# Attention probabilities as the stationary operand of the products with V, in a fused attention and recurrent kernel

### What is the reference?

```python
def attn(x, w_q, w_k, w_v, w_u, b_u):
    q, k, v = ((x @ w).reshape(bs, n, 16, 64) for w in (w_q, w_k, w_v))
    dot = einsum('bqhd,bkhd->bhqk', q / 8, k / 8)
    dot = where(causal, dot, -inf)
    att = softmax(dot, axis=-1)
    return einsum('bhqk,bkhd->bqhd', att, v).reshape(bs, n, 1024) @ w_u + b_u

def ffn(x, ...):                    # c: one state per position, x[t]: sequence t
    for t in range(16):
        f = sigmoid(x[t] @ wf.T + c @ uf.T + bf)
        i = sigmoid(x[t] @ wi.T + c @ ui.T + bi)
        g = tanh(x[t] @ wc.T + c @ uc.T + bc)
        c = f * c + i * g
    return tanh(x @ wo.T + c @ uo.T + bo)

x = x + layernorm(attn(layernorm(x)))
x = x + layernorm(ffn(layernorm(x)))
```

### Which lines change?

The operands of the products with V change places: 128 query columns of the probabilities are stationary, V with its column of ones (65 columns) is moving. The sums then stand with query rows on partitions, one block of 128 rows in each of two PSUM banks; products for a block are issued only while keys of it are alive (steps 0 to 7 for block 0, all 16 for block 1). Since whole blocks are read, the probabilities left of the living columns must be zero: the three `ex` buffers are cleared at the start, and from step 3 on the mask clears 48 more columns to the left. VectorE takes the reciprocals of the denominators and multiplies straight out of PSUM; ScalarE's copy, logarithm and exponential and the trip through `rd` go away. The result is stored by rows and transposed when it is loaded for `wu`.

```diff
-    masks_d = din("masks", [128, 64], BF16)
+    masks_d = din("masks", [128, 256], BF16)
-    rd = dint("rd", [64, 1024], BF16)
-    ofd = dint("ofd", [NB, 8, 128, 256], BF16)
+    ofd = dint("ofd", [NB, NQ, D], BF16)
...
@@ SyncE
-            def broadcast_row(a):
-                sp.wait_ge(s_rst, 16 * (a + 1))
-                if a > 0:
-                    sp.wait_ge(s_nrm, a)
-                sp.dma_start(out=rbt[0:64, :],
-                             in_=bass.AP(rd.tensor, rd.offset + 1024 * a, [[0, 64], [1, 1024]])
-                             ).then_inc(s_bc, 16)
             def store_nrm(a):
-                sp.wait_ge(s_nrm, a + 1)
                 b, n = divmod(a, 4)
-                dst = bass.AP(ofd.tensor, ofd.offset + 262144 * b + 65536 * n,
-                              [[256, 64], [16384, 4], [1, 256]])
-                sp.dma_start(out=dst, in_=sub3(nrm[0:64, :], 0, [256, 4], [1, 256])
-                             ).then_inc(s_nst, 16)
+                for blk in range(2):
+                    sp.wait_ge(s_nrm, 2 * a + blk + 1)
+                    sp.dma_start(out=ofd[b, 128 * blk:128 * (blk + 1), 256 * n:256 * (n + 1)],
+                                 in_=nrm[a % 2][blk]).then_inc(s_nst[a % 2], 16)
@@ load_of
-                sp.dma_start(out=sub3(oft[t % 2], 0, [256, 8], [1, 256]), in_=src
-                             ).then_inc(s_of[t % 2], 16)
+                for blk in range(2):
+                    sp.dma_start_transpose(out=sub3(oft[t % 2], 128 * blk, [256, 8], [1, 128]),
+                                           in_=ofd[t, 128 * blk:128 * (blk + 1), :]
+                                           ).then_inc(s_of[t % 2], 16)
...
-                if i == 6 and 1 <= a <= 64:
-                    broadcast_row(a - 1)
-                if i == 13 and 1 <= a <= 64:
+                if i == 4 and 1 <= a <= 64:
                     store_nrm(a - 1)
@@ GpSimd, setup
+            for i in range(NEX):
+                ms = gp.memset(ex[i], 0.0)
@@ VectorE
-            def normalize(a):
-                ve.wait_ge(s_bc, 16 * (a + 1))
-                ve.wait_ge(s_ave, a + 1)
-                if a > 0:
-                    ve.wait_ge(s_nst, 16 * a)
-                ve.tensor_mul(nrm[0:64, :], avs[0:64, :], rbt[0:64, :]).then_inc(s_nrm, 1)
+            def normalize(a, blk):
+                ve.wait_ge(s_av, 16 * a + (8 if blk == 0 else 16))
+                if a >= 2:
+                    ve.wait_ge(s_nst[a % 2], 32 * (a // 2))
+                r = rec[a % 2][blk]
+                chain(ve.reciprocal(sub3(r, 0, [1, 4], [1, 1]),
+                                    sub3(PB, 512 * blk + 64, [65, 4], [1, 1])))
+                chained()
+                ve.tensor_tensor(sub3(nrm[a % 2][blk], 0, [64, 4], [1, 64]),
+                                 sub3(PB, 512 * blk, [65, 4], [1, 64]),
+                                 sub3(r, 0, [1, 4], [0, 64]), ALU.mult).then_inc(s_nrm, 1)
...
                 if 0 <= A < KVS:
-                    diag = sub3(ex[A % NEX], 16 * i, [256, 4], [1, 16])
+                    zc = 48 if i >= 3 else 0
+                    diag = sub3(ex[A % NEX], 16 * i - zc, [256, 4], [1, 16 + zc])
                     ve.wait_ge(s_exp, A + 1)
-                    ve.tensor_tensor(diag, diag, sub3(mtab, 0, [16, 4], [1, 16]),
+                    ve.tensor_tensor(diag, diag, sub3(mtab, 48 - zc, [64, 4], [1, 16 + zc]),
                                      ALU.min).then_inc(s_msk, 1)
-                if 1 <= a <= 64 and i == 10:
-                    normalize(a - 1)
+                if 0 <= a < 64 and i == LAG + 8:
+                    normalize(a, 0)
+                if 1 <= a <= 64 and i == LAG:
+                    normalize(a - 1, 1)
@@ ScalarE
-                if i == LAG - 1 and 1 <= a <= 64:
-                    evac_av(a - 1)
-                if i == LAG and 1 <= a <= 64:
-                    row_ln(a - 1)
-                if i == LAG + 1 and 1 <= a <= 64:
-                    row_exp(a - 1)
@@ TensorE, av(A)
-                if i == 0 and a > 0:
-                    te.wait_ge(s_ave, a)
-                for hq in range(4):
-                    mm = te.matmul(PB[0:65, 256 * hq + vs:256 * (hq + 1)],
-                                   va[a % 2][:, 260 * i + 65 * hq:260 * i + 65 * (hq + 1)],
-                                   ex[A % NEX][:, 256 * hq + vs:256 * (hq + 1)],
-                                   start=(i == 0 and hq % 2 == 0), stop=(i == 15),
-                                   skip_group_check=True)
+                for blk in range(i // 8, 2):
+                    if i == 0 and a > 0:
+                        te.wait_ge(s_nrm, 2 * a - 1 + blk)
+                    for hq in range(4):
+                        q0 = 256 * hq + 128 * blk
+                        mm = te.matmul(PB[:, 512 * blk + 65 * hq:512 * blk + 65 * (hq + 1)],
+                                       ex[A % NEX][:, q0:q0 + 128],
+                                       va[a % 2][:, 260 * i + 65 * hq:260 * i + 65 * (hq + 1)],
+                                       start=(i == 0 and hq == 0), stop=(i == 7 + 8 * blk),
+                                       skip_group_check=True)
                 mm.then_inc(s_av, 1)
```

More of the change, by code:

```diff
@@ L102, in build_program @@
     qb = [at(f"qb{i}", 1024, BF16) for i in range(2)]
[L103 to L106, removed]
+    o_nrm = here()
+    nrm = [[at(f"nrm{p}_{k}", 256, BF16) for k in range(2)] for p in range(2)]
+    rec = [[at(f"rec{p}_{k}", 4, F32) for k in range(2)] for p in range(2)]
+    o_cuo = here()
+    top[0] += 4096
     o_xs = here()
@@ L112, in build_program @@
     ones1 = at("ones1", 128, BF16)
-    mtab = at("mtab", 64, BF16)
+    mtab = at("mtab", 256, BF16)
     bnb = [at(f"bnb{i}", 12, F32) for i in range(4)]
@@ L155, in build_program @@
     bo_row = at("bo_row", 1024, BF16, o_lnb + 6144)
-    cuo = [at(f"cuo{i}", 1024, BF16, o_avs + 2048 * i) for i in range(2)]
+    cuo = [at(f"cuo{i}", 1024, BF16, o_cuo + 2048 * i) for i in range(2)]
     hs = [at(f"hs{i}", 1024, F32, o_lnf1 + 4096 * i) for i in range(8)]
@@ L196, in build_program @@
         s_av = sem("s_av")
[L197 to L200, removed]
         s_nrm = sem("s_nrm")
-        s_nst = sem("s_nst")
+        s_nst = [sem(f"s_nst{i}") for i in range(2)]
         s_wl = {n: sem("s_wl_" + n) for n in FFN}
@@ L284, in load_of @@
             def load_of(t):
-                sp.wait_ge(s_nst, 64 * (t + 1))
+                for i in range(2):
+                    sp.wait_ge(s_nst[i], 64 * (t + 1))
                 if t >= 2:
                     sp.wait_ge(s_u, 2 * (t - 1))
-                src = bass.AP(ofd.tensor, ofd.offset + 262144 * t,
-                              [[256, 128], [32768, 8], [1, 256]])
-                sp.dma_start(out=sub3(oft[t % 2], 0, [256, 8], [1, 256]), in_=src
-                             ).then_inc(s_of[t % 2], 16)
+                for blk in range(2):
+                    sp.dma_start_transpose(out=sub3(oft[t % 2], 128 * blk, [256, 8], [1, 128]),
+                                           in_=ofd[t, 128 * blk:128 * (blk + 1), :]
+                                           ).then_inc(s_of[t % 2], 16)
             def load_xm(w):
@@ L447, in _ @@
             for i in range(2):
-                ms = gp.memset(qb[i], 0.0)
+                gp.memset(qb[i], 0.0)
+            for i in range(NEX):
+                ms = gp.memset(ex[i], 0.0)
             ms.then_inc(s_setup, 1)
@@ L678, in _ @@
                     mc = A - U0 - 2
-                    zero = sub3(mtab, 0, [0, 4], [1, 64])
+                    zero = sub3(mtab, 0, [64, 4], [1, 64])
                     for dst in (cc, cb[0]):
@@ L683, in _ @@
             chained()
-            ve.tensor_scalar(sub3(cb[0], 1792, [64, 4], [1, 64]), sub3(mtab, 0, [0, 4], [1, 64]),
+            ve.tensor_scalar(sub3(cb[0], 1792, [64, 4], [1, 64]), sub3(mtab, 0, [64, 4], [1, 64]),
                              0.0, incc[:, 7:8], ALU.mult, ALU.add).then_inc(s_c0, 1)
@@ L741, in rstd @@
                 sc.activation(rs[z % 4], rs[z % 4], AF.Exp, scale=-0.5).then_inc(s_rs, 1)
[L743 to L760, removed]
             def small_chain(inst):
@@ L944, in u_part @@
                 if dc0 == 0:
-                    te.wait_ge(s_of[t % 2], 16 * (t // 2 + 1))
+                    te.wait_ge(s_of[t % 2], 32 * (t // 2 + 1))
                     if w == 0:
@@ L976, in gate_x @@
                 if n == 2:
-                    te.wait_ge(s_ave, 64)
+                    te.wait_ge(s_nrm, 128)
                 if n >= 3:
@@ L1103, in make_masks @@
     m = np.where(rk <= 16 * core + jj, KEEP, 0.0)
+    m = np.concatenate([np.zeros((128, 48)), m], axis=1)
     return np.ascontiguousarray(np.tile(m, (1, 4)).astype(ml_dtypes.bfloat16))
```

### What does the profiler show before the change?

The page is one execution under the profiler, slowest core; times in us unless marked ns, Lnnn a source line. Parts: engine busy times, 40 slices in busy tenths (PEclk is TensorE's granted clock), DMA queues, the critical chain, the costliest instruction groups (busy, mean ns, idle before and its releaser), DMA issues.

```text
span 3540.6 us, 78875 instructions; the slowest of 8 cores (3530.1 to 3540.6 us)
## 1 busy us (share of the span) xinstructions
PE 3369.3 (95%) x26788; PEld 2440.2 (69%) x26788; DVE 2018.4 (57%) x5205; ACT 1252.0 (35%) x2326; POOL 427.7 (12%) x382
## 2 busy tenths in 40 slices
PE   2899999999999999999999999999899999999997
PEld 1666676776777677677677667767568787878853
DVE  3555565555556556556565555654355555555458
ACT  0334433443433443443343344343322222222222
POOL 2111111111111111111111111110000000000013
PEclk8999999999999999999999999999989999999999
DMA  8956766776776776777656555543332222222348
GB/s 193 182 147 142 144 136 149 150 141 143 153 141 137 155 144 139 152 148 136 136 138 171 132 133 133 127 115 99 102 103 76 78 64 78 76 78 64 111 139 289
DMA packets 422352, 466.67 MB, mean 132 GB/s; under 512 B 315664, under 2 KB 348432, under 8 KB 411472
## 3 DMA queue, kind: packets, MB, share of 16 engines
q1 hardware_dynamic: 414864, 436.32, 50.6%
q0 software_dynamic: 6976, 25.17, 5.7%
q10 hardware_dynamic: 128, 0.13, 0.0%
HBM read 354.46 MB, written 75.63 MB: 121 GB/s over the span
## 4 chain that ended last, share of the span: by engine, by line
PE 87%; DVE 3%; ACT 3%; DMA 3%; issue 2%; SPq 0%; DVEq 0%; POOL 0%; ACTq 0%; POOLq 0%
PE PB L914 25%; PE PB L937 23%; PE PB L888 7%; PE PA L874 7%; PE PA L998 5%; PE PA L982 5%; PE PB L926 3%; PE PB L955 3%; PE PB L998 3%; PE PB L982 2%; PE PA L1045 1%; PE PB L1045 1%; ACT qb L797 1%; ACT qb L796 1%; DMA lnf<-lnb 1%
## 5 line engine op out<-in xcount | busy, mean ns | idle before, releaser
L914 PE MATMUL PB<-lnf,wb 128*128 128x512 bf16 x4096 | 1048.3, 380 | 117.0 <-DMA lnf<-lnb 67.9
L810 ACT ACTIVATE ex<-PA 128x1024 bf16<-128x1024 f32 (+15 forms) x1024 | 638.8, 624 | 1406.3 <-PE PA L874 1186.5
L937 PE MATMUL PB<-wb,lnf 128*128 128x256 bf16 x8192 | 1064.7, 273 | 5.9 <-DVE va L639 5.8
L937 PEld LDWEIGHTS PB<-wb,lnf 128*128 128x128 bf16 x8192 | 764.5, 98 | 86.8 <-issue 10.9
L639 DVE CAST va<-PB 128x256 bf16<-128x256 f32 x1024 | 434.8, 425 | 500.0 <-PE PB L937 499.8
L914 PEld LDWEIGHTS PB<-lnf,wb 128*128 128x128 bf16 x4096 | 379.8, 98 | 461.7 <-issue 151.2
L458 POOL TENSOR_SCALAR lnb<-xs,nm,rs 128x1024 bf16<-128x1024 f32 x256 | 309.3, 1208 | 2045.7 <-ACT rs L741 2045.6
L655 DVE CAST kf<-PB 128x512 bf16<-128x512 f32 x512 | 354.2, 692 | 291.5 <-PE PB L914 281.9
L888 PEld LDWEIGHTS PB<-ex,va 128*65 128x65 bf16 x4096 | 352.1, 112 | 219.7 <-issue 9.5
L888 PE MATMUL PB<-ex,va 128*65 128x256 bf16 (+15 forms) x4096 | 422.3, 224 | 7.4 <-DVE ex L661 6.2
L661 DVE TENSOR_TENSOR ex<-ex,mtab 128x64 bf16<-128x64 bf16 x1024 | 287.5, 281 | 244.0 <-ACT ex L810 243.6
(11 more groups left out here) (131 smaller groups left out, 2997.9 us busy)
## 6 DMA issues: line engine op xcount, KB each, us to landing
xs<-xg SPq DMA_DIRECT2D x256, 512.0 KB, 5.3
wb<-wscr SPq DMA_DIRECT2D x60, 1536.0 KB, 8.2
xs<-xm SPq DMA_DIRECT2D x32, 512.0 KB, 3.9
x1d<-xs SPq DMA_DIRECT2D x32, 512.0 KB, 2.6
x1r<-x1d SPq DMA_DIRECT2D x32, 512.0 KB, 6.4
y<-x1r SPq DMA_DIRECT2D x32, 512.0 KB, 6.9
rbt<-rd SPq DMA_DIRECT2D x64, 128.0 KB, 5.1
ofd<-nrm SPq DMA_DIRECT2D x64, 128.0 KB, 7.4
```

The source lines that it names most:

```text
L810: sc.activation(sub3(ex[A % NEX], vs, [256, 4], [1, 256 - vs]), sub3(PT[A % 2], vs, [256, 4], [1, 256 - vs]), AF.Exp, scale=1.0 / 64.0).th ...
L914: mm = te.matmul(KP, wb[u % 2][:, 256 * dmc + 128 * hl:256 * dmc + 128 * (hl + 1)], lnf[b % 2][:, 2048 * dmc + 512 * g4:2048 * dmc + 512 * ...
L937: mm = te.matmul(VP, lnf[b % 2][:, 2048 * dmc + 128 * i:2048 * dmc + 128 * (i + 1)], wb[u % 2][:, 2048 + 256 * dmc:2048 + 256 * (dmc + 1)] ...
```

### How long did it take before?

| | |
|---|---|
| median of 3 runs | 3541.51 us (3541.45 to 3544.59) |
| span of the profiled execution, slowest core | 3540.6 us |
| spans of the 8 cores | 3530.1 to 3540.6 us |
| granted TensorE clock, both dies | 0.990 |
| PE busy | 3369.3 us (95%) |
| PEld (weight loads) busy | 2440.2 us (69%) |
| DVE (VectorE) busy | 2018.4 us (57%) |
| ACT (ScalarE) busy | 1252.0 us (35%) |
| POOL (GpSimd) busy | 427.7 us (12%) |
| PE share of the chain that ended last | 87% |
| L914, K projection, 4,096 matmuls | 1048.3 us busy |
| L937, V projection, 8,192 matmuls | 1064.7 us busy |
| L888, products with V, 4,096 matmuls | 422.3 us busy |
| L874, scores, 2,048 matmuls | 406.2 us busy |
| L661, causal mask on VectorE, 1,024 | 287.5 us busy |

### What was predicted before the run?

The prediction took TensorE to bound the attention stage and summed 3541.5 - 55 (shorter products with V) + 83 (wait for the release) + 3 (loads and memsets) to about 3572 us, range 3530 to 3612.

### What happened to the run time?

Run time went up by 1.2%.

The changed kernel takes 3583.26 us (median of 4 runs, 3580.27 to 3585.69), the kernel before 3541.48 us in the same comparison (3538.85 to 3544.59). The ratio is 1.0116, with a 95% interval of 1.0101 to 1.013: 42 us slower, at the same granted clock (0.990 to 0.992 on every core).

What follows compares the result with a forecast made beforehand.

Steps and rivals of the forecast that it cites:

- The products with V get cheaper: TensorE, attention stage: 96 products of 65 columns per unit at 32 ns cost 3.1 us against 4.0 us, 55 us less in all.
- The second block's release: Start of a unit: TensorE waits for VectorE's normalization behind the mask of step 2, about 1.3 us per unit, 83 us.
- ScalarE's relief and the missing round trip: Attention: ScalarE loses three operations per unit and the reciprocals' trip through memory goes, none of it on the path.
- The wider mask fits into VectorE's idle time: VectorE, attention: the mask grows fourfold in 13 of 16 steps, with idle time for it in most steps.
- the clearing at the start and the transposing loads: Extra memsets at the start and slower transposing loads at the end of attention: 3 us allowed.
- The rival: Products with V: 65 columns run at 27 ns, saving 85 us, wait some 0.9 us; about 3517 us; faster 0.17.

### Why was the prediction right, and where its terms missed?

The kernel became slower because TensorE waits at the start of each of 63 units for VectorE to empty a PSUM buffer. The products with V of the second block of rows can't start until VectorE has normalized the old sums, and VectorE has that work behind the mask of the new unit's step 2, so behind the scores and the exponential of that step. The slot of the products in step 2, from their first start to the start of what TensorE does next, grew from 0.44 us to 1.66 us. With the normalization moved ahead of that mask and nothing else touched, the kernel took 3491.7 us where the changed one took 3583.3 us, and the slot fell to 0.26 us. In the kernel before, with ScalarE's copy of the sums moved behind the exponential of the same step, the time rose from 3541 to 3627 us. The first run shows that the wait is the cause, the second that such a wait costs as much with the old operands.

Point by point:

- *The products with V get cheaper, by 55 us, if those of 65 columns keep the floor of 32 ns.* They do. Four start within 0.13 us and eight within 0.26 us, 32 ns each; in the kernel before, four of 16 columns took 0.13 us as well. With the normalization moved ahead their slots sum to 224.9 us against 275.5 us before; 3.9 us of these belong to the wider mask (below), so the stream alone saves 54.5 us. That this is so near to 55 is in part luck. The forecast's own figures, 4.0 us less 3.1 us in 64 units, make 58 us and not 55. And the measured slots are 4.3 us per unit before and 3.5 us with the normalization moved, because in both kernels they hold about 20 us in all of short waits that the forecast left out (step 12 has one, see the last section); the two cancel. The Trainium skill, "TensorE: Matmul & The Clock Gate", section "Wait — 56ns, not 53.3ns?", says that starts never come closer than about 25 ns, however short the product; the traces here agree that there is a floor and show it at 32 ns, each product with a weight load of its own. The same page, section "Back-to-back issue gap", gives about 81 ns for one load and one product of 128 columns in sustained streams; if a product of 65 columns cost as much, that would be, as an estimate, 498 us for all 6,144. The slots show 225 us, in short groups between long products, and the measurement decides.
- *The second block's release costs about 1.3 us per unit, 83 us in all.* It costs 89.0 us: the slots of step 2 take 105.9 us with the wait and 16.9 us with the normalization moved ahead, 1.41 us in 63 units. The chain was as said: scores, exponential, mask, reciprocal, multiplication. The term was 6 us too small. It allowed 0.73 us from the end of the mask to the release, and the trace has 0.85 us (1062.16 to 1063.01): between the end of the reciprocal and the start of the multiplication lie 0.11 us, and between the end of the multiplication (1062.86) and the next product 0.15 us, of which the sum had only a part. It also counted 64 units where the first has no such wait.
- *ScalarE's relief and the missing round trip bring nothing.* So it was: ScalarE's busy time fell from 1252.0 to 1050.0 us, and the slots of scores, K, V and Q are the same within 0.8 us.
- *The wider mask fits into VectorE's idle time, and 3 us are for the clearing at the start and the transposing loads.* This step failed in its parts, though its size was near. The forecast put the mask at nothing and it costs 4 us: with the mask narrow in every step the slots of the products with V are 3.9 us shorter, both in the changed kernel and in the one with the normalization moved ahead. The clearing of the three buffers costs nothing visible: it takes GpSimd 2.76 us from 5.60 us on, and GpSimd's first LayerNorm work starts at 9.62 us, in the kernel before at 9.65 us. TensorE's wait for the attention result went from 3.7 to 4.1 us with the transposing loads.
- *The rival: it could end faster, at 27 ns per product and a wait of only 0.9 us.* Both halves fell: 32 ns and 1.4 us.

Sum of what was measured: -54.5 + 89.0 + 3.9 = +38.4 us, against +38.8 us in the attention stage, mean of the cores. The kernel's time rose by 42 us, where 31 us were forecast. The wait gives 6 us of the difference and the mask 4 us, while the 3 us allowed for loads and clearing hardly show. The last 3 us lie outside the attention stage (2.5 us in the mean of the cores) or in which core is the slowest; no run takes them apart.

The busy time of TensorE tells none of this. The products' busy time fell by 47 us while the kernel lost 42 us. The Trainium skill, "Perfetto Trace Analysis", section "Identifying the Most-Contended Engine", warns that matmul busy time is no good measure of how close TensorE is to its limit, and gives as the reason that pipelined instructions look smaller in a trace. This case's trace agrees with the warning and not with the reason: four products of 65 columns are shown as 0.29 us where they hold TensorE for 0.13 us, so they look larger.

### What carries over to other kernels?

When the emptying of an accumulator moves to another engine, look at what stands ahead of it in that engine's order, not only at how long it takes: 0.6 us of work cost TensorE 1.4 us per unit because it stood behind a mask that waited for TensorE's own scores, and one moved call turned 1.2% slower into 1.4% faster. Put the release of a buffer that the busiest engine wants next ahead of all work that itself waits for that engine. And judge a shorter stream by the distance between the starts of groups, since a wait that comes with it hides in a smaller busy time.

### What did the runs show of the hardware?

Weight loads of 128 columns are recorded shorter than loads of 65. The two lines are the loads for the products with V, first in the kernel before (65 columns of V, 112 ns), then in the kernel after (128 columns of probabilities, 98 ns). The other loads of 128 columns, for the K and V projections, are recorded with 98 ns in both kernels.

```profile
L888 PEld LDWEIGHTS PB<-ex,va 128*65 128x65 bf16 x4096 | 352.1, 112 | 219.7 <-issue 9.5
```

```profile
L861 PEld LDWEIGHTS PB<-va,ex 128*128 128x128 bf16 x6144 | 332.2, 98 | 313.5 <-issue 90.0
```

In both forms the product behind such a load held the engine 32 ns at least. This goes with a rule of the Trainium skill, "TensorE: Matmul & The Clock Gate", section "Weight-path perf modes — Fast Weight Load (FWL) and DoubleRow", by which the fast weight load is on when the number of weights is 128 and the type is not FP32; no run here switches it by itself.

The mask on VectorE takes four times as long when it starts beside a LayerNorm pass of GpSimd. From the timeline of after, masks of steps 11 and 12 of a unit:

```profile
1005.05 1.19 POOL L446 TENSOR_SCALAR lnb<-xs,nm,rs 128x1024 bf16<-128x1024 f32 x1 [6.87 <-ACT rs L737]
1005.33 1.05 DVE L655 TENSOR_TENSOR ex<-ex,mtab 128x256 bf16<-128x256 bf16 x1
...
1006.31 0.41 DVE L632 CAST va<-PB 128x256 bf16<-128x256 f32 x1
...
1006.43 0.29 PE L861 MATMUL PB<-va,ex 128*128 128x65 bf16 x4
...
1006.87 1.03 PE L910 MATMUL PB<-wb,lnf 128*128 128x256 bf16 x8
1007.24 0.27 DVE L655 TENSOR_TENSOR ex<-ex,mtab 128x256 bf16<-128x256 bf16 x1
```

The same operation takes 0.27 us in the next step and 1.05 us here, where it ends 0.14 us after GpSimd's pass. In the kernel before it is 0.95 us for the narrow mask at this place. This is where the 4 us of the wide mask come from. The cast of V stands behind the mask in VectorE's order, and the V projection of step 12 (L910) waits for that cast: it starts 0.44 us after the first product with V, where four products take 0.13 us. The slot of step 12 is this long in 42 of 64 units. With the mask narrow in every step the mask is 0.95 us long at this place, and in the same 42 units the slot is 0.34 us: 0.10 us in 42 units is 4.2 us. So the path from the mask to TensorE is shown; that GpSimd's pass is what holds the mask up is read from the times alone, and no run moves that pass.
